# Rotary attention in a fused transformer: partner rows by a VectorE shuffle in place of a second TensorE product

**Profiler page.** The page is one execution under the profiler, slowest core; times in us unless marked ns, Lnnn a source line. Parts: engine busy times, 40 slices in busy tenths (PEclk is TensorE's granted clock), DMA queues, the critical chain, the costliest instruction groups (busy, mean ns, idle before and its releaser), DMA issues. The chain is left out here.

```text
span 2649.2 us, 72210 instructions
## 1 busy us (share of the span) xinstructions
PE 2314.2 (87%) x21404; PEld 1817.0 (69%) x21404; DVE 1822.2 (69%) x8013; ACT 1445.2 (55%) x3445; POOL 1353.3 (51%) x1540
## 2 busy tenths in 40 slices
PE   7999999698999809799997999589979999999986
PEld 5777777365777608577775777467757777777755
DVE  4777777566899726478885799656646777777646
ACT  2444444224788606477774566355546666666614
POOL 4787877002777443488782656233314544444501
PEclk9999999898999959899998999799989999999978
DMA  2000000331000116400001000000000000000001
GB/s 77 3 0 0 0 0 0 103 79 70 2 0 0 51 33 195 120 3 0 0 0 42 2 1 0 0 2 1 0 24 2 1 0 0 0 0 0 0 0 33
DMA packets 44039, 55.98 MB, mean 21 GB/s; under 512 B 6800, under 2 KB 29417, under 8 KB 43564
## 3 DMA queue, kind: packets, MB, share of 16 engines
q1 hardware_dynamic: 41580, 49.37, 6.5%
q0 software_dynamic: 2304, 4.79, 0.5%
HBM read 47.11 MB, written 9.74 MB: 21 GB/s over the span
## 5 line engine op out<-in xcount | busy, mean ns | idle before, releaser
L1120 POOL TENSOR_TENSOR a_sm<-a_sm,a_top 128x512 f32<-128x512 f32 x512 | 520.5, 1040 | 165.8 <-DVE a_top L910 165.8
L910 DVE CUSTOM_DVE_ANT_0 a_sm<-bank,cst 128x128 f32<-128x128 f32 (+1 forms) x1024 | 296.6, 353 | 101.0 <-PE bank L769 86.4
L1037 ACT ACTIVATE a_pr<-a_sm 128x512 f32<-128x512 f32 x512 | 313.6, 629 | 88.0 <-POOL a_sm L1120 48.8
L2948 POOL TENSOR_TENSOR a_pr<-a_sm,a_rden 128x512 f32<-128x512 f32 x192 | 197.1, 1048 | 228.2 <-DVE a_rden L2734 227.8
L783 PE MATMUL bank<-cst,a_pr 128*128 128x128 f32 x2304 | 307.8, 277 | 1.3 <-ACT a_pt L1047 1.1
L1047 ACT ACTIVATE a_pt<-bank 128x512 f32<-128x512 f32 x432 | 240.4, 591 | 123.2 <-PE bank L783 120.4
L783 PEld LDWEIGHTS bank<-cst,a_pr 128*128 128x128 f32 x2304 | 258.3, 142 | 29.9 <-issue 18.7
L2708 DVE CUSTOM_DVE_ANT_0 a_sm<-bank,cst 128x256 f32<-128x256 f32 (+1 forms) x512 | 149.8, 353 | 52.4 <-PE bank L2592 45.1
L803 PEld LDWEIGHTS bank<-a_pt,a_v 128*32 128x32 f32 x4608 | 117.7, 110 | 92.0 <-issue 70.8
L803 PE MATMUL bank<-a_pt,a_v 128*32 128x128 f32 x4608 | 155.6, 276 | 11.4 <-issue 5.3
L910 DVE CUSTOM_DVE_ANT_0 a_sm<-bank,bias 128x256 f32<-128x256 f32 (+1 forms) x512 | 146.2, 353 | 26.4 <-PE bank L769 23.6
(11 more groups left out here) (492 smaller groups left out, 5930.9 us busy)
## 6 DMA issues: line engine op xcount, KB each, us to landing
f_w<-in_l_w SPq DMA_DIRECT2D x40, 256.0 KB, 3.2
f_spread<-gate_rows SPq DMA_DIRECT2D x16, 512.0 KB, 7.9
W<-in_l_w SPq DMA_DIRECT2D x2, 2048.0 KB, 9.6
x_sorted<-in_l_blank SPq DMA_DIRECT2D x4, 660.0 KB, 7.6
f_xin<-x_sorted SPq DMA_DIRECT2D x10, 264.0 KB, 3.5
X<-in_x SPq DMA_DIRECT2D x4, 512.0 KB, 7.6
bias<-bias_rows SPq DMA_DIRECT2D x1, 2048.0 KB, 8.2
X<-y_rows SPq DMA_DIRECT2D x8, 256.0 KB, 5.1
```

Source lines behind the costliest of these rows:

```text
L910: ins = dve.tensor_tensor_reduce(sm[j][:, m * kw:(m + 1) * kw], sbank[j][:, m * kw:(m + 1) * kw], mk, 1.0, 3.0e38, ALU.add, ALU.min, top[: ...
L1037: act.activation(pr[j][:, :], sm[j][:, :], ACT.Exp, scale=-1.0).then_inc(S["probs"], 1)
L1120: pool.tensor_tensor(whole, whole, top[:, qt, a:a + m].unsqueeze(2).to_broadcast([P, m, kw]), ALU.subtract).then_inc(S["shifted"], 1)
L2948: pool.tensor_tensor(pr[j][:, :].rearrange("p (h k) -> p h k", k=kw), sm[q % 2 * 4 + j][:, :].rearrange("p (h k) -> p h k", k=kw), rden[:, ...
```

**Old kernel.**

| | before |
|---|---|
| median time, us (3 runs) | 2651.15 (2651.12 to 2651.44) |
| span of the profiled execution, us | 2649.2 |
| TensorE busy over the span | 87% |
| VectorE | 69% |
| ScalarE | 55% |
| GpSimd | 51% |

**Reference program.**

```
inv = 1.0 / 10000 ** (arange(0, d, 2) / d)
emb = concat([outer(arange(256), inv)] * 2, -1)          # 256 x d
rotated(x) = concat([-x[..., d//2:], x[..., :d//2]], -1)
roped(x) = x * cos(emb) + rotated(x) * sin(emb)
```

**Change tried.** In both attentions, the rotary weights' columns are reordered on the host so that the two dimensions that turn together lie in neighbouring rows. Each rotary step has one product in place of two. VectorE multiplies it by both tables (the bank's 256 columns are read twice); one step later it swaps neighbouring rows of the sine half with a shuffle, and GpSimd adds that to the cosine half. The tables' signs move accordingly, and the buffers of the table products go from two to four in the first attention. The order of the steps changes in both.

In the first attention, the key norm factors, spread over all partitions by a product with a matrix of ones before, are transposed, stored to DRAM in the opening stage, and loaded with a broadcast once per sequence. The step of the values is split in two, one for each half of the tokens. The weights with swapped halves are neither loaded nor folded.

```diff
@@ opening_stage
             for k in next_weights:
                 load_weights(core, sp, k)
+            sp.wait_ge(rkv_out, 1 + CREDIT)
+            sp.dma_start(rms_rows, rkv_rows[:, :]).then_inc(rms_stored, 16)
...
-            pe.matmul(bank[6][:, :], fold["wqT"], fold["wqrot"], start=True, stop=True).then_inc(folded, 1)
...
+            pe.wait_ge(rkv_ready, 1 + CREDIT)
+            pe.transpose(bank[3][0:TILES + 4, 0:P], rkv[:, :], ident).then_inc(rkv_turned, 1)
...
+            act.wait_ge(rkv_turned, 1 + CREDIT)
+            act.activation(rkv_rows[:, :], bank[3][0:TILES + 4, 0:P], ACT.Copy).then_inc(rkv_out, 1)
@@ both attentions
+SWAPPED = [p ^ 1 for p in range(32)]
+class PairedNarrow(NarrowSteps):
+    def multiply_tables(self, dve, core, B, PRE, j, table):
+        return dve.tensor_tensor(B["tt"][self.rank(j) % self.turns][:, :, :], over(PRE[:, 0:SEQ], [P, 2, SEQ], 1),
+                                 table.rearrange("p (a t) -> p a t", a=2), ALU.mult)
+
+    def swap(self, dve, core, B, S, seq, j):
+        k = self.rank(j) % self.turns
+        dve.wait_ge(S[self.out_of(j)], self.nth_out(seq, j) + CREDIT)
+        carry_waits(core, dve)
+        dve.stream_shuffle(B["tr"][k][:, :], B["tt"][k][:, 1, :], SWAPPED).then_inc(S["swapped"], 1)
+
+    def add_swapped(self, pool, B, S, seq, j, dst):
+        r = self.rank(j)
+        k = r % self.turns
+        pool.wait_ge(S["swapped"], seq * self.ropes + r + 1 + CREDIT)
+        return pool.tensor_tensor(dst, B["tt"][k][:, 0, :], B["tr"][k][:, :], ALU.add).then_inc(S["rope_added"], 1)
@@ second attention (RotaryNarrow)
-        self.kinds = ["q", "k", "v"]
+        self.kinds = ["k", "q", "v"]
...
-            pe.matmul(PRE[:, 0:SEQ], w(f"l1_w{k}"), B["xs"][b][:, :], start=True, stop=True)
-            return pe.matmul(PRE[:, SEQ:2 * SEQ], w(f"l1_w{k}rot"), B["xs"][b][:, :], start=True, stop=True)
+            return pe.matmul(PRE[:, 0:SEQ], w(f"l1_w{self.kinds[j]}"), B["xs"][b][:, :], start=True, stop=True)
@@ first attention (LatentNarrow)
+    turns = 4
+    behind = 2
-        self.kinds = ["rms", "cq", "ck"] + ["q", "q", "k", "k"] * 2 + ["v"]
-        self.engine = ["act", "act", "dve"] + ["dve"] * 9
+        self.kinds = ["cq", "q", "q", "ck", "k", "k", "q", "q", "k", "k", "v", "v"]
+        self.engine = ["act"] + ["dve"] * 11
...
+        def whole(seq):
+            sp.wait_ge(S["k_ready"], seq + CREDIT)
+            sp.dma_start(B["rms"][:, :], rows[:, bass.ds(seq * SEQ, SEQ)].to_broadcast([P, SEQ])).then_inc(S["rms_in"], 16)
...
-        if kind == "rms":
-            pe.wait_ge(S["diagonal"], seq + 1 + CREDIT)
-            return pe.matmul(PRE[:, 0:SEQ], core.const("ones"), B["rms_diagonal"][b][:, :, :], start=True, stop=True)
...
-        pe.matmul(PRE[:, 0:SEQ], w, xs[:, :], start=True, stop=True)
-        return pe.matmul(PRE[:, SEQ:2 * SEQ], rot, xs[:, :], start=True, stop=True)
+        return pe.matmul(PRE[:, 0:SEQ], w, xs[:, :], start=True, stop=True)
...
+        if self.kinds[j - 1] in ("q", "k"):
+            self.swap(dve, core, B, S, seq, j - 1)
```

More of the change, by code:

```diff
@@ L47, in rope_tables @@
     c, s = np.cos(emb).T, np.sin(emb).T.copy()
-    s[: dim // 2] *= -1.0
-    one = np.concatenate([np.full((content, SEQ), through, np.float32), c], 0)
-    two = np.concatenate([np.zeros((content, SEQ), np.float32), s], 0)
+    s[dim // 2:] *= -1.0
+    pairs = np.arange(dim).reshape(2, dim // 2).T.reshape(-1)
+    one = np.concatenate([np.full((content, SEQ), through, np.float32), c[pairs]], 0)
+    two = np.concatenate([np.zeros((content, SEQ), np.float32), s[pairs]], 0)
     pad = np.zeros((P, 2, SEQ), np.float32)
@@ L394, in act_flip, with opening_stage @@
                            banks[k % 2][:, :], ACT.Copy).then_inc(flip_out, 1)
-def opening_stage(core, ctx, F, rkv, next_weights=()):
+def opening_stage(core, ctx, F, rkv, rkv_rows, rms_rows, rms_stored, next_weights=()):
     nc, X, XT, bank = core.nc, core.X, core.XT, core.bank
@@ L415, in opening_stage @@
         mean_ready, std_ready = sem("mean_ready"), sem("std_ready")
+        rkv_ready, rkv_turned, rkv_out = sem("rkv_ready"), sem("rkv_turned"), sem("rkv_out")
         sem("credits")
         all_fold, at, fold = weight(core, 0, "l0_fold"), 0, {}
-        for name, rows, cols in (("wqT", 64, 128), ("wqall", 64, 640), ("wqrot", 64, 512), ("wkvT", 32, 128), ("wkdec", 32, 128),
+        for name, rows, cols in (("wqT", 64, 128), ("wqall", 64, 640), ("wkvT", 32, 128), ("wkdec", 32, 128),
                                  ("wvdec", 32, 128), ("gkv", 32, 1)):
@@ L465, in _ @@
                 pe.wait_ge(x_loaded[g * LOADS // GROUPS], 16 + CREDIT)
-                if g >= 5:
-                    pe.wait_ge(folded_out, g - 4 + CREDIT)
+                if g in (5, 7):
+                    pe.wait_ge(folded_out, (g - 3) // 2 + CREDIT)
                 for t in range(G):
@@ L501, in _ @@
             dve.wait_ge(folded, 2 + CREDIT)
-            dve.tensor_copy(F["qrot"][:, :], bank[6][:, :]).then_inc(folded_out, 1)
-            dve.wait_ge(folded, 3 + CREDIT)
             dve.tensor_copy(F["q"][:, 0:P], bank[7][:, 0:P])
@@ L511, in _ @@
             dve.wait_ge(std_ready, 1 + CREDIT)
-            dve.reciprocal(rkv[:, 0:TILES], std[:, :])
+            dve.reciprocal(rkv[:, 0:TILES], std[:, :]).then_inc(rkv_ready, 1)
 class Narrow:
@@ L739, in _ @@
                 load_weights(core, sp, k)
-            steps.sync(sp, core, B, S, all_quads, at_quad, in_loop, NQ)
+            steps.sync(sp, core, B, S)
         @block.tensor
@@ L963, in step @@
                     if steps.roped and steps.kinds[j] in "qk":
-                        dve.wait_ge(S["rope_added"], seq * steps.ropes + max(steps.rank(j) - 1, 0) + CREDIT)
+                        dve.wait_ge(S["rope_added"], seq * steps.ropes + max(steps.rank(j) - steps.turns + 1, 0) + CREDIT)
                     if first:
@@ L1175, in copy_x, with sync @@
         pass
-    def sync(self, sp, core, B, S, all_quads, at_quad, in_loop, NQ):
+    def sync(self, sp, core, B, S):
         pass
@@ L1202, in spread, with alloc_pairs @@
                                   ALU.mult)
-class RotaryNarrow(NarrowSteps):
+SWAPPED = [p ^ 1 for p in range(32)]
+class PairedNarrow(NarrowSteps):
     roped = True
+    def alloc_pairs(self, sb, sem, B, S):
+        B["tt"] = [sb(f"tt{i}", [P, 2, SEQ]) for i in range(self.turns)]
+        B["tr"] = [sb(f"tr{i}", [P, SEQ]) for i in range(self.turns)]
+        S["swapped"] = sem("swapped")
+    def multiply_tables(self, dve, core, B, PRE, j, table):
[11 more added lines that the diff above has]
+        return pool.tensor_tensor(dst, B["tt"][k][:, 0, :], B["tr"][k][:, :], ALU.add).then_inc(S["rope_added"], 1)
+class RotaryNarrow(PairedNarrow):
     ropes = 2
+    turns = 2
     def __init__(self, stage, hd):
-        self.kinds = ["q", "k", "v"]
+        self.kinds = ["k", "q", "v"]
         self.engine = ["dve"] * 3
@@ L1219, in alloc @@
         B["kx"] = [sb(f"kx{i}", [P, 4, SEQ]) for i in range(2)]
-        B["tt"] = [sb(f"tt{i}", [P, 2, SEQ]) for i in range(2)]
+        self.alloc_pairs(sb, sem, B, S)
     def wait_q_and_k(self, pe, S, seq, q):
@@ L1230, in pe @@
         if self.kinds[j] in "qk":
-            k = self.kinds[j]
-            pe.matmul(PRE[:, 0:SEQ], w(f"l1_w{k}"), B["xs"][b][:, :], start=True, stop=True)
-            return pe.matmul(PRE[:, SEQ:2 * SEQ], w(f"l1_w{k}rot"), B["xs"][b][:, :], start=True, stop=True)
+            return pe.matmul(PRE[:, 0:SEQ], w(f"l1_w{self.kinds[j]}"), B["xs"][b][:, :], start=True, stop=True)
         for t in range(2):
@@ L1238, in dve @@
     def dve(self, dve, core, B, S, PRE, j, b, seq):
+        if j:
+            self.swap(dve, core, B, S, seq, j - 1)
         if self.kinds[j] in "qk":
-            table = core.const("rope8" + self.kinds[j])
-            return dve.tensor_tensor(B["tt"][j % 2][:, :, :].rearrange("p a b -> p (a b)"), PRE[:, :], table, ALU.mult)
+            return self.multiply_tables(dve, core, B, PRE, j, core.const("rope8" + self.kinds[j]))
         return dve.tensor_copy(own_columns(self.hd, B["v"][b], 0, 2),
@@ L1245, in pool @@
     def pool(self, pool, core, B, S, j, b, seq):
[L1246 to L1252, removed]
+        if j == 1:
             pool.wait_ge(S["k_ready"], seq + CREDIT)
-        pool.tensor_tensor(dst[:, 0, :], tt[:, 0, :], tt[:, 1, :], ALU.add).then_inc(S["rope_added"], 1)
-        if kind == "k":
-            pool.wait_ge(S["rope_added"], 2 * seq + 2 + CREDIT)
+            self.add_swapped(pool, B, S, seq, 0, B["k"][:, 0, :])
+            pool.wait_ge(S["rope_added"], 2 * seq + 1 + CREDIT)
             self.spread(pool, core, B["kx"][b][:, :, :], B["k"][:, 0:1, :], core.const("heads8"), P, 4
                         ).then_inc(S["k_ready"], 1)
+        if j == 2:
+            self.add_swapped(pool, B, S, seq, 1, B["q"][b][:, 0, :])
 class PlainNarrow(NarrowSteps):
@@ L1310, in pool, with __init__ @@
         ins.then_inc(S["k_ready"], 1)
```

(89 more changed lines are left out.)

**Forecast.** The prediction took TensorE to bound both attentions, with VectorE becoming the first's limit: 2651 less 41 us (first attention), less 4 (second), plus 4 (opening) gives 2610 us, range 2592 to 2634.

**Effect.** New time over old: 1.0221, so slower.

The kernel takes 2711.41 us (four runs, 2706.42 to 2712.61) where it took 2651.3 in the same comparison: a ratio of 1.0221, 95% interval 1.0207 to 1.0236. It is slower. The profiled execution spans 2704.6 us, 55.4 more than the one of before.

The account below looks back on a forecast made before the run.

Parts of the forecast that it names:

- TensorE bounds both stages: Both attentions: TensorE, busy 49.47 and 49.99 of 50 us, sets the time; it falls from 25.7 to about 20.2 us a first-attention sequence.
- VectorE becomes the limit at 22.2 us, the stage runs at 23.4: First attention: VectorE rises from 19.3 to about 22.2 us a sequence; with waits some 23.4, 41 us less over sixteen.
- The price of a shuffle: First attention: each of eight added VectorE shuffles of 256 columns costs 0.36 us, priced like the masking pass.
- VectorE is nearly full, 4 us gained: Second attention: TensorE loses 1.2 us a sequence, VectorE goes from 14.7 to 15.4; gain 0.25 us a sequence, 4 in all.
- Opening: Before the first scores: the factors' transpose, store and reload add perhaps 4 us, partly paid back by shorter weight loads.
- The strongest way to a slower kernel: Both attentions: shuffles cost as much as a 512-column table product and stall VectorE, delaying masks; near 2665 us; slower 0.06.

**Why the prediction was wrong.**

I forecast 2610 us, within 2592 to 2634; the kernel took 2711.4 where it had taken 2651.3.

**The main cause.** The two attentions are set by VectorE's queue and its round trip with TensorE's scores, not by TensorE alone. VectorE's next masks wait for scores, the scores wait for VectorE's norm and table products of the quad before, and work put into VectorE's queue adds to the period while work taken from TensorE mostly does not. The proof has two halves. With the shuffles of the first attention cut to 8 of 256 columns and every instruction and wait kept, that stage fell by 31.0 us. With the kernel before relieved of its second products and nothing added, about 77 us less of TensorE's time by their rows, the same stage fell by only 15.7 us, from 416.5 to 400.8; in the second attention a steady sequence fell by 0.44 us for 1.2 us of products. So the 59.1 us that the two stages lost are, in the first attention, 32.2 us of the shuffles' columns and 18.0 us of code that VectorE's loop fetched again, against 15.7 us of relief; in the second, 11.7 us for the late shuffle of the queries and 4.9 us of the shuffles' columns, against 3.2 us of relief, with some 12 us that were not told apart.

**"TensorE bounds both stages": the step that failed.** It rested on busy shares of 99% and more. Those shares stand in the trace, but the removed products had filled time in which TensorE would have waited for VectorE. In the kernel before with only those products left out, the share in the first attention dropped to 92%, with TensorE waiting for VectorE's norm and table products. The rows that could have told it were VectorE's own: of 6 us of waiting in a sequence of 26 us, 3.3 were for scores, which depend on VectorE itself, and only 2.0 for step products. By those rows the relief could hardly have been worth more than the 2.0 us a sequence. I took 5.5 us off TensorE and, with the shuffles added to VectorE, 2.6 off the stage; for the 4.8 us of second products alone the stage gave back 1.0.

**"VectorE becomes the limit at 22.2 us, the stage runs at 23.4": the work right, the period wrong.** VectorE's busy time is 38.61 of 50 us, 21.7 us of a sequence of 28.1, close to the 22.2 forecast. But I treated its idle time as slack that goes when TensorE is relieved. The wait for scores stayed at 3.3 to 3.6 us a sequence.

**The price of a shuffle: right.** 0.36 us of VectorE's time was forecast, 0.33 is what the trace shows from its start to the next instruction's. The Trainium skill, on the page "VectorE: DVE Perf Modes", section "The perf-mode tier table", has the shuffle at one rate for all types, about 2400 ns for 2048 elements; an estimate from that is 0.30 us for 256, and the trace's 0.33 is a tenth above it.

**Not foreseen: VectorE's loop fetches its code again.** The first attention's loop grew from 329 to 391 VectorE instructions, two sequences to a turn. Before, one of the two code queues of the profile moved nothing from 148 to 460 us; after, it moved five packets of 8 KB in each turn, and VectorE stood idle for up to 3.1 us at the loop's head with its scores ready. With VectorE's queue laid out without a loop the stage fell by 18.0 us, from 449.8 to 431.8; the same edit on the kernel before moved it by 1.9. The forecast had no term for this. The Trainium skill, "Runtime: NRT & Kernel Launch", section "Instruction fetch mechanics", says that a taken branch to code outside the window held by the sequencer makes it fetch that code by DMA before it goes on. The trace shows such a stall. The same section of the Trainium skill gives a window of two blocks of 256 instructions for most engines, which by length alone could hold the 391; the fetches in each turn show that this loop was not held.

**Second attention, "VectorE is nearly full, 4 us gained": wrong by an order of steps.** The change puts the queries last and shuffles them one step after their product, so that their addition falls into the last quad, and the next sequence's scores wait for it. TensorE stood idle for 2 us a sequence, and in every third or fourth sequence its granted clock then fell from 2.4 to 1.2 GHz for 3.4 us. With each shuffle put right behind its table product the stage fell from 287.7 to 276.0 us, and a steady sequence from 18.07 to 16.94, where the kernel before took 16.14. This could have been read ahead of the run: the scores' wait for all additions is in the kernel's text. Of the remaining 14 us over before, 4.9 are the shuffles' columns (271.1 with 8 columns in place of 256), and a single wait of 4.1 us of TensorE near the stage's start, while code moved, is in it too; the rest was not isolated.

**Opening: 4 us of cost forecast, 3.7 us gained.** Of the 3.7 us, 1.5 lie ahead of the first step's product (29.90 us where it stood at 31.38), so the opening gained on balance, the store and reload of the factors included. The other 2.2 lie in the first sequence's own steps, which make nine products fewer.

**The strongest way to a slower kernel** was named as VectorE's queue delaying the masks in both stages, because a shuffle costs as much as a table product of 512 columns and stalls on the product just issued, with 2665 us. The direction was that; the means were not. The shuffle did not cost a table product's 0.68 us, and it did not stall on the product just issued.

The first attention's sum, in us from stage to stage: 416.5, less 15.7 for the products taken out, plus 32.2 for the shuffles' columns (399.6 against 431.8, both without the loop), plus 18.0 for the fetch, is 451.0; measured 449.8. The last two terms are steps between the same runs, so the one thing that the sum tests is that the stage without both costs, 399.6, meets the stage relieved of its products, 400.8.

**What to carry to other kernels.**

A busy share near 100% does not say that an engine sets the time: work that fills another engine's round trip looks the same. List what the other engines in the loop wait for, and count as gain only the waits that the removed work itself ends; work added to an engine that the others wait for counted almost in full here. When a step is split into two, follow the second half to its reader in the next turn of the loop, and count the instructions of the loop's body: the code queue's row of the profile tells whether code still moves once the loop runs.

**What the runs showed of the hardware that was not expected.**

VectorE's loops of up to 343 instructions in this kernel fetched no code once past their first turns (the longest none from 2200 to 2500 us); the one of 391 fetched 40 KB in every turn of some 56 us and stood for 3.05 us at its head ahead of six of its seven turns. Laid out without a loop, the same work went with a packet of 8 KB about every 23 us and showed no wait for it: here straight code was free, the branch back was not. Each shuffle brings a load of its pattern, recorded at 14 ns, and starts without a gap behind it. In the second attention a stretch of 3 us in which TensorE was busy for 1.03 us was followed by 3.4 us at 1.2 GHz.
